# Two layers of graph attention on eight cores: the output product, layer norm, next x and next v taken by chunks of rows, and heads swapped by half

**Profiler page.** One profiled execution on the slowest core, in us unless ns is written; L12 is line 12 of the kernel. 1 busy time (PEld: TensorE's weight loads), 2 busy tenths in 40 slices (PEclk: granted clock), 3 DMA queues, 4 the chain that ended last, 5 costly groups with the idle time before them and its releaser, 6 DMA issues.

```text
span 306.4 us, 6406 instructions; the slowest of 8 cores (300.1 to 306.4 us)
## 1 busy us (share of the span) xinstructions
PE 278.2 (91%) x2180; PEld 186.3 (61%) x2180; DVE 226.4 (74%) x593; ACT 227.3 (74%) x554; POOL 107.1 (35%) x88
## 2 busy tenths in 40 slices
PE   7899997899998989779999798999899999989990
PEld 7668673667665567447676445754676745555670
DVE  1296597655787888986649748689667699999993
ACT  4447898769698984976678849359668799977842
POOL 0490967111169316385318204012213400122031
PEclk9959999999999999989999977899999999999997
DMA  7991399582292571581207829006524705628402
GB/s 180 251 235 37 84 218 217 129 198 79 49 258 50 132 195 36 140 207 67 72 2 159 185 53 210 12 3 152 124 70 98 178 0 119 160 56 187 140 0 104
DMA packets 18688, 37.12 MB, mean 121 GB/s; under 512 B 4320, under 2 KB 10208, under 8 KB 18656
## 3 DMA queue, kind: packets, MB, share of 16 engines
q1 hardware_dynamic: 18656, 36.72, 49.0%
HBM read 12.06 MB, written 1.57 MB: 44 GB/s over the span
## 4 chain that ended last, share of the span: by engine, by line
PE 59%; DVE 11%; SPq 9%; issue 7%; ACT 6%; DMA 5%; POOL 2%; ACTq 0%; DVEq 0%; POOLq 0%
PE ps_work L704 23%; PE ps_s L811 12%; SPq L478 9%; PE ps_work L819 8%; PE ps_work L850 5%; DMA moved_probs<-swapped 5%; DVE minus_s L1053 4%; PE ps_work L838 4%; ACT minus_s L953 3%; PE ps_s L789 2%; DVE swapped L1072 2%; PE ps_work L868 1%; DVE x_rows L1148 1%; ACT turned_probs L967 1%; POOL xT_lo L580 1%
## 5 line engine op out<-in xcount | busy, mean ns | idle before, releaser
L1053 DVE CUSTOM_DVE_ANT_0 minus_s<-ps_s,bias 128x512 f32<-128x512 f32 x192 | 123.2, 684 | 58.6 <-PE ps_s L811 52.1
L953 ACT ACTIVATE minus_s<-minus_s,minus_max 128x512 f32<-128x512 f32 x192 | 137.5, 719 | 37.7 <-DVE minus_max L1053 37.5
L811 PE MATMUL ps_s<-k_sb,q_sb 32*128 32x512 f32 x384 | 68.7, 665 | 1.7 <-DVE minus_max L1053 0.9
L819 PE MATMUL ps_work<-ident,minus_s 128*128 128x128 f32 x416 | 59.6, 279 | 5.1 <-ACT minus_s L953 2.3
L819 PEld LDWEIGHTS ps_work<-ident,minus_s 128*128 128x128 f32 x416 | 47.5, 142 | 25.8 <-issue 11.6
L1072 DVE STREAM_TRANSPOSE swapped<-minus_s 128x512 f32<-128x512 f32 x88 | 57.6, 688 | 4.0 <-ACT minus_s L953 3.9
L967 ACT ACTIVATE turned_probs<-ps_work 128x512 f32<-128x512 f32 x91 | 53.4, 587 | 3.9 <-PE ps_work L819 3.8
L953 ACT ACTIVATION_READ_ACCUMULATOR minus_s<-minus_s,minus_max 128x1 f32 x192 | 37.2, 194 | 0.0
L811 PEld LDWEIGHTS ps_s<-k_sb,q_sb 32*128 32x128 f32 x384 | 20.9, 190 | 23.7 <-issue 14.3
L850 PE MATMUL ps_work<-moved_probs,v_sb 128*32 128x256 f32 x352 | 23.0, 404 | 4.7 <-DMA moved_probs<-swapped 4.7
L576 POOL TENSOR_SCALAR bias<-raw 128x512 f32<-128x512 f32 x8 | 15.4, 1926 | 30.6 <-DMA raw<-in_adj_dram 17.4
(11 more groups left out here) (100 smaller groups left out, 335.4 us busy)
## 6 DMA issues: line engine op xcount, KB each, us to landing
moved_probs<-swapped SPq DMA_DIRECT2D x176, 128.0 KB, 2.5
raw<-in_adj_dram SPq DMA_DIRECT2D x7, 512.0 KB, 4.0
x_rows<-in_x_dram SPq DMA_DIRECT2D x2, 768.0 KB, 10.6
out_dram<-x_rows SPq DMA_DIRECT2D x8, 192.0 KB, 1.9
turned_probs<-in_x_turned_dram SPq DMA_DIRECT2D x3, 256.0 KB, 5.1
scratch<-in_x_turned_dram SPq DMA_DIRECT2D x1, 768.0 KB, 8.0
turned_probs<-in_L_gnn_Wv_dram SPq DMA_DIRECT2D x1, 576.0 KB, 7.8
x_rows<-in_L_gnn_Wo_dram SPq DMA_DIRECT2D x1, 576.0 KB, 7.9
```

Source lines behind the costliest of these rows:

```text
L811: pe.matmul(ps_s[:, t % GH, :], q_sb[rows, g, P * c:P * c + P], k_sb[rows, g, :], start=True, stop=True, tile_position=(HD * h, 0)).then_i ...
L819: mm = pe.transpose(to[:, P * kc:P * kc + P], probs[:, t // GH % HELD, t % GH, P * kc:P * kc + P], ident[:])
L953: act.activation(probs[:, t // GH % HELD, t % GH, :], minus_s[:, t // GH % HELD, t % GH, :], ACT.Exp, bias=minus_max[at], scale=-1.0, accu ...
L1053: dve.tensor_tensor_reduce(minus_s[:, t // GH % HELD, t % GH, :], ps_s[:, t % GH, :], bias[:, 2 * half + c, :], -1.0, BIG, ALU.add, ALU.mi ...
```

**Old kernel.**

- median of 3 runs: 305.79 us (305.14 to 306.99)
- profiled execution: 308.38 us, span of its slowest core 306.4 us
- spans of the 8 cores: 300.1 to 306.4 us
- mean granted clock, slowest core: 0.961
- TensorE matmul busy: 278.2 us (91%)
- VectorE, ScalarE busy: 226.4 us, 227.3 us (74% each)
- GpSimd busy: 107.1 us (35%)

**Task.**

```python
def layer0(x, adj):
    scale = 384 ** -0.5
    q, k, v = heads(x @ Wq0.T), heads(x @ Wk0.T), heads(x @ Wv0.T + bv0)
    scores = einsum('bqhd,bkhd->bhqk', q, k) * scale + (adj + adj)[:, None]
    scores = where(any(scores != 0, axis=-1), scores, -inf)
    out = einsum('bhqk,bkhd->bqhd', nan_to_num(softmax(scores)), v)
    return out @ Wo0.T + bo0

def layer1(x, adj):
    q, k, v = heads(x @ Wq1 + bq1), heads(x @ Wk1 + bk1), heads(x @ Wv1 + bv1)
    scores = q @ k.T / sqrt(32) + beta * adj
    scores = where(adj > 0, scores, -9e15)
    return merge(softmax(scores) @ v)

x = layernorm(x + layer0(x, adj))
x = layernorm(x + layer1(x, adj))
```

**Modification.** In layer 0's post work each chunk of 128 rows now has its own mean, deviation and layer norm, where before all four chunks had one mean step and one deviation step. The epsilon is added by GpSimd instead of VectorE. The transposing `x` for layer 1 is done by chunk of rows (four pieces of three transposes) instead of by feature block (three pieces of four), and the v product of a chunk waits for that chunk's piece alone; q and k still wait for all. The heads of a group that go by VectorE's swap are now chosen by the half of the rows (heads 0 and 1 in the first half, 2 and 3 in the second), where before it was by the chunk's parity; the count of swaps stays. The move of a unit's last group is issued at the end of that unit's DMA list, ahead of the next unit's adjacency load, instead of behind it. A k product is spread over three slots instead of two, and nearly all entries of the slot table are changed. The diff, cut to what matters:

```diff
 
 
 
-PARTS = {"x": 1, "q": 1, "k": 2, "v": 1, "n": 1, "w": 1, "r": 1, "m": 1}
+PARTS = {"x": 1, "q": 1, "k": 3, "v": 1, "n": 1, "w": 1, "r": 1, "m": 1}
...
 SCHEDULES = {
     (0, 0): [
-        ("v", "own", 0, 0), ("v", "own", 1, 1), ("v", "own", 2, 4), ("v", "own", 3, 4), ("k", "own", 1, 8),
-        ("q", "own", 1, 9), ("q", "own", 2, 13), ("k", "own", 2, 16), ("v", "next", 0, 28),
-        ("q", "next", 0, 31), ("k", "next", 0, 32), ("q", "next", 1, 32), ("v", "next", 1, 36),
-        ("v", "next", 2, 37), ("k", "next", 1, 43), ("v", "next", 3, 44)],
+        ("v", "own", 0, 0), ("v", "own", 1, 2), ("v", "own", 2, 4), ("k", "own", 1, 4), ("v", "own", 3, 5),
+        ("q", "own", 1, 9), ("q", "own", 2, 15), ("k", "own", 2, 16), ("v", "next", 0, 24),
+        ("q", "next", 0, 25), ("q", "next", 1, 28), ("k", "next", 0, 33), ("v", "next", 1, 34),
+        ("v", "next", 2, 35), ("k", "next", 1, 43), ("v", "next", 3, 45)],
     (0, 1): [
-        ("q", "own", 2, 1), ("r", "post", 0, 4), ("k", "own", 2, 12), ("r", "post", 1, 13),
-        ("r", "post", 2, 13), ("w", "post", 0, 18), ("w", "post", 1, 20), ("w", "post", 2, 21),
-        ("w", "post", 3, 22), ("x", "next", 0, 30), ("x", "next", 1, 31), ("x", "next", 2, 32),
-        ("k", "next", 0, 34), ("q", "next", 0, 36), ("v", "next", 0, 36), ("q", "next", 1, 38),
-        ("k", "next", 1, 41), ("v", "next", 1, 42), ("v", "next", 2, 46), ("v", "next", 3, 46)],
+        ("q", "own", 2, 1), ("k", "own", 2, 10), ("r", "post", 0, 11), ("r", "post", 1, 12),
+        ("r", "post", 2, 14), ("w", "post", 0, 17), ("w", "post", 1, 20), ("w", "post", 2, 21),
+        ("w", "post", 3, 22), ("x", "next", 0, 24), ("x", "next", 1, 27), ("x", "next", 2, 29),
+        ("v", "next", 0, 29), ("v", "next", 1, 29), ("x", "next", 3, 30), ("v", "next", 2, 30),
+        ("k", "next", 0, 33), ("k", "next", 1, 33), ("q", "next", 0, 35), ("q", "next", 1, 38),
+        ("v", "next", 3, 46)],
     (1, 0): [
-        ("q", "own", 2, 0), ("k", "own", 2, 4), ("r", "post", 0, 8), ("r", "post", 1, 12),
-        ("r", "post", 2, 14), ("w", "post", 0, 19), ("w", "post", 1, 20), ("w", "post", 2, 22),
-        ("w", "post", 3, 22), ("x", "next", 0, 32), ("x", "next", 1, 32), ("x", "next", 2, 32),
-        ("v", "next", 0, 35), ("q", "next", 0, 35), ("k", "next", 0, 36), ("v", "next", 1, 36),
-        ("v", "next", 2, 43), ("k", "next", 1, 45), ("v", "next", 3, 46), ("q", "next", 1, 46)],
+        ("q", "own", 2, 1), ("k", "own", 2, 1), ("r", "post", 0, 8), ("r", "post", 1, 11),
+        ("r", "post", 2, 14), ("w", "post", 0, 18), ("w", "post", 1, 19), ("w", "post", 2, 20),
+        ("w", "post", 3, 21), ("x", "next", 0, 24), ("x", "next", 1, 26), ("v", "next", 0, 27),
+        ("x", "next", 2, 27), ("v", "next", 1, 29), ("x", "next", 3, 30), ("v", "next", 2, 32),
+        ("q", "next", 0, 35), ("k", "next", 0, 36), ("k", "next", 1, 42), ("q", "next", 1, 46),
+        ("v", "next", 3, 46)],
     (1, 1): [
-        ("q", "own", 2, 3), ("k", "own", 2, 18), ("n", "post", 0, 21), ("n", "post", 1, 25),
-        ("n", "post", 2, 28), ("n", "post", 3, 30), ("m", "own", 0, 42), ("m", "own", 1, 45)],
+        ("q", "own", 2, 1), ("k", "own", 2, 16), ("n", "post", 0, 16), ("n", "post", 1, 25),
+        ("n", "post", 2, 29), ("n", "post", 3, 30), ("m", "own", 0, 41), ("m", "own", 1, 46)],
...
-NORM_SLOT = (24, 32)
-
-NORMED_SLOT = (26, 36)
-
-WEIGH_AT = (7, 11)
+NORM_SLOT = 34
+
+MEAN_AT = ((20, 21, 22, 24), (20, 21, 24, 24))
+
+NORMED_AT = ((23, 25, 27, 29), (21, 24, 26, 27))
+
+NORMED_SLOT = 36
+
+WEIGH_AT = (6, 10)
 
 O_COPY_AT = 12
...
-LAST_ON_ACT = (35, 36, 36, 39, 40, 46)
-
-HEADS = ((2, 3, 0, 1), (0, 1, 2, 3))
-
-SWAPPED = 2
+LAST_ON_ACT = (35, 36, 38, 39, 40, 48)
+
+SWAPPED = (2, 2)
...
 
     wave = t // GH
     block, c = wave // 2, wave % 2
-    return block, block // 2, block % 2, c, HEADS[c][t % GH]
+    half = block % 2
+    return block, block // 2, half, c, (t + half * SWAPPED[0]) % GH
+
+
+def in_swapped_set(t):
+
+    return t % GH < SWAPPED[t // (2 * GH) % 2]
 
 
 def swapped_on_dve(unit, t):
 
-    return t % GH < SWAPPED and moves(unit, t // (GH * C))
+    return in_swapped_set(t) and moves(unit, t // (GH * C))
...
-def chunk_of(h, half, swapped):
-
-    return 2 * half + ((h < SWAPPED) if swapped else (h >= SWAPPED))
-
-
-def row_of(h, half):
-
-    return GH * half + (h + SWAPPED) % GH
+def half_of(h, swapped):
+
+    return int((h < SWAPPED[0]) != swapped)
 
...
+        eps_added, rstd_out = signal("eps_added", C, 1), signal("rstd_out", C, 1)
...
-        per_job = {"m": (0, 0), "x": (0, G), "q": (G, G), "k": (G, G), "v": (C, C), "n": (0, C), "r": (G, 0), "w": (C, 0)}
+        per_job = {"m": (0, 0), "x": (0, C), "q": (G, G), "k": (G, G), "v": (C, C), "n": (0, C), "r": (G, 0), "w": (C, 0)}
...
-                if not starting:
-                    move_group(post, G - 1)
                 move_group(own, 0)
...
                     load_adj(nxt, 1)
+                move_group(own, G - 1)
...
-            def invert_deviation(unit, done, chunks):
-                pool.wait_ge(var_out.sem, var_out.at(unit, done))
-                pool.tensor_tensor(rstd[:, chunks], var_eps[:, chunks], pow_col[:, chunks], ALU.pow)\
+            def invert_deviation(unit, first, end, done):
+                pool.wait_ge(mean_out.sem, mean_out.at(unit, end))
+                pool.tensor_scalar(var_eps[:, first:end], mean_var[:, first:end, 1], LN_EPS, None, ALU.add)\
+                    .then_inc(eps_added.sem, 1)
+                pool.wait_ge(eps_added.sem, eps_added.at(unit, done))
+                pool.tensor_tensor(rstd[:, first:end], var_eps[:, first:end], pow_col[:, first:end], ALU.pow)\
                     .then_inc(rstd_out.sem, 1)
...
-                if post is not None:
-                    invert_deviation(post, 1, slice(0, C))
+                if post is not None and post.layer == 0:
+                    for c in range(C):
+                        invert_deviation(post, c, c + 1, c + 1)
+                elif post is not None:
+                    invert_deviation(post, 0, C, 1)
...
                 if kind == "x":
-                    if i == 0:
-                        pe.wait_ge(normed.sem, normed.at(Unit(0, unit.graph), C))
-                    for c in range(C):
-                        mm = pe.transpose(ps_job[:, P * c:P * c + P], x_rows[:, unit.graph, c, P * i:P * i + P],
+                    pe.wait_ge(normed.sem, normed.at(Unit(0, unit.graph), i + 1))
+                    for g in range(G):
+                        mm = pe.transpose(ps_job[:, P * g:P * g + P], x_rows[:, unit.graph, i, P * g:P * g + P],
                                           ident[:])
...
-                        pe.wait_ge(job_out["x"].sem, job_out["x"].at(unit, G))
+                        pe.wait_ge(job_out["x"].sem, job_out["x"].at(unit, x_parts(unit)))
...
                 elif kind == "v":
+                    if unit.layer and part == 0:
+                        pe.wait_ge(job_out["x"].sem, job_out["x"].at(unit, i + 1))
+                    elif i == 0 and part == 0:
+                        pe.wait_ge(job_out["x"].sem, job_out["x"].at(unit, G))
                     if i == 0 and part == 0:
-                        pe.wait_ge(job_out["x"].sem, job_out["x"].at(unit, G))
...
-                return seat("o", unit, g)[HD * h:HD * h + HD].rearrange("p (e c q) -> p e c q", e=2, c=2)
+                return seat("o", unit, g)[HD * h:HD * h + HD].rearrange("p (e n) -> p e n", e=2)
...
-                        of = moved_probs[:].rearrange("p a (e r) c q -> p e r c a q", e=2)
-                        mm = pe.matmul(sum_at(unit, g, h)[:, :, chunk_of(h, 0, True)], value(nth_group(unit, g), kc, h),
-                                       of[:, :, row_of(h, 0), kc], start=(kc == 0), stop=(kc == C - 1))
+                        of = moved_probs[:].rearrange("p a (h e) c q -> p h c e a q", e=2)
+                        mm = pe.matmul(sum_at(unit, g, h)[:, half_of(h, True)], value(nth_group(unit, g), kc, h),
+                                       of[:, h, kc], start=(kc == 0), stop=(kc == C - 1))
...
                 if kind == "x":
-                    act.activation(xT_hi[:, i, :], ps_job, ACT.Copy).then_inc(job_hi[kind].sem, 1)
+                    act.activation(xT_hi[:, :, P * i:P * i + P], feature_blocks(ps_job), ACT.Copy)\
+                        .then_inc(job_hi[kind].sem, 1)
...
-                dve.transpose(swapped[:, n % 2, :, row_of(h, half)].rearrange("p k c q -> p c k q"),
+                dve.transpose(swapped[:, n % 2, :, 2 * h + c].rearrange("p k c q -> p c k q"),
                               probs[:, t // GH % HELD, t % GH, :].rearrange("p (c k q) -> p c k q", c=C, k=C))\
                     .then_inc(swap_out.sem, 1)
...
                 if kind == "x":
                     dve.wait_ge(job_hi[kind].sem, job_hi[kind].at(unit, i + 1))
```

(50 more changed lines are left out.)

**Forecast.** TensorE was taken to bound the two middle units, except at handovers, where it waits. Gains of 6.2 us plus 1 us of clock, less costs of 1 and 2 us, net 4.2 us: 305.8 - 4.2 = 301.6 us, range 296.5 to 306.8.

**Effect.** Change in run time: -1.6%.

The changed kernel takes 301.72 us (median of 4 runs, 300.86 to 301.97), the kernel before 306.39 us (4 runs). The ratio is 0.9844, 95% interval 0.9801 to 0.9887: faster by 1.6%. In some executions the cores of a die ran at a lower clock and the time was up to 30 us longer; these count in the medians of the experiments, but not in the ratios and the averages.

A forecast was written before the change was run, and what follows sets the result against it.

The forecast's parts named there:

- The handover of layer 0's second unit: TensorE's waits there for the last normed row and last low part of x, 4.0 us, shrink by 3 us.
- The second handover: Same place in the next unit, where TensorE is idle 1.45 us of 8 us: 1.2 us gained.
- The moves: Last group's move queued ahead of the adjacency load and stores: 2 us of TensorE's 4.7 us of waits gained.
- The clock: TensorE's clock, at 0.69 to 0.89 of full in three stretches, gives back perhaps 1 us through fewer waits.
- The costs: 1 us for layer norm steps among the output products, 2 us for waits passed to ScalarE or VectorE.
- the way to 310 us: VectorE waits eight times about 0.8 us for GpSimd's deviations, delaying maxima, scores, exponentials: 310 us; slower by over 1%: 0.17.

**Why the prediction was right.**

The forecast was 301.6 us by a gain of 4.2 us; 301.72 us were measured, a gain of 4.7 us (ratio 0.9844, interval 0.9801 to 0.9887). **The main cause is two parts of the change that need each other: the handover of layer norm, x and v by chunks in its new slots, and the last group's move ahead of the adjacency load.** With the move alone put ahead in the kernel before, the ratio was 0.995 (305.2 us); with the move alone put back behind the load in the changed kernel it was 1.0013 (306.56 us), so the handover without it gained nothing; both give 0.9844. That the sum came within 0.2 us of the measured time is in part luck, as its terms erred in both directions.

- **The handover of layer 0's second unit, predicted 3 us of 4.0 us of TensorE's waits.** The mechanism was right, the term too large. The 2.0 us wait for the last normed row became 0.8 us and the 2.0 us wait for the last low part of x went, but the wait ahead of the first output product grew to 2.1 us from 1.2 us: in the new table that product stands one slot earlier (17), and the last of the transposes that feed it one later (14). ScalarE carries out its 192 exponentials in one order, so they time the stretches: the 32 over this handover took 54.6 us in place of 56.8 us on the mean core, 2.2 us less.
- **The second handover, predicted 1.2 us.** Too small: the same measure fell from 52.8 to 50.1 us (1.0 us of it is also there with the move alone), and the 16 exponentials behind it gained 1.5 us more. These 1.5 us come with the slot table: they are there too when the transposes wait for all chunks, and not in the old slots.
- **Chunks and slots need each other.** With the new slots, but with transposes that wait for all four chunks, the kernel took 313.4 us, 11.6 us more than the changed kernel. On the slowest core TensorE waited 1.6 us for rows and 2.5 us for low parts in the first handover and 2.8 us for low parts in the second, and VectorE and ScalarE then waited for TensorE. The new mechanisms in the old slots took 308.6 us. How the two share the gain isn't shown; together they are worth 3.5 us once the move is ahead (305.2 to 301.7 us).
- **The moves, predicted 2 us.** The forecast took TensorE's 4.7 us of waits for moved tiles on the slowest core and counted less than half of them, as not all were for a unit's last group. That reading was good: one was, of 2.27 us. What it left out is what came behind this wait: the granted clock was at its lower level, and the 32 products that had waited took 3.62 us in place of 1.93 us, so that the stretch was 4.0 us longer on this core. The load was not only bytes ahead of the move: it first waited for the last bias made from its tile. Before, the previous products with the moved tile had ended at 156.2 us and the swaps still earlier, but the move went out at 161.9 us; in the changed kernel it goes out at 158.17 us, 0.03 us behind its last swap. Alone, the move ahead gained 1.4 us on the slowest core (0.5% of the time); its removal from the changed kernel cost 4.8 us, with waits of 0.8 to 4.0 us on all eight cores near 175 us. Why it weighs more there is only partly known: taking the products with v one slot later cut these waits to 0.5 to 1.8 us, but lost as much elsewhere. The prediction also had the move pass the stores of the output, but these stood behind it before the change too. Of the three moves of a last group one passed an adjacency load; the first passed a piece of weights, and for the third the order stayed.
- **What was left out: the time is the slowest core's.** All cores run one program, yet before they ended 6.3 us apart in the profiled execution, and after 1.1 us. Over all runs the mean core gained 3.1 us and the slowest 4.6 us. The stretch in which the move is awaited took 19.9 to 23.9 us by core before, and 19.9 us on every core after. A third of the gain is this closing of the spread, and a sum over the rows of one core doesn't tell it from a gain of all cores.
- **The clock, predicted to give 1 us.** Not isolated. The low clock in the first handover is gone (0.79 to 1.00 in 128 to 136 us) and so is the one behind the 2.27 us wait; another came at 112 to 120 us (0.79), behind the 2.1 us wait for the attention's low part, and 184 to 192 us stayed low (0.69 to 0.58). The mean clock over all runs rose from 0.964 to 0.968. An estimate from these two means is 0.004 of 300 us, 1.2 us.
- **The costs, predicted 3 us, and the way to 310 us.** The feared wait of VectorE for GpSimd's deviations did not come: the eight norm steps show no wait at all, since one to five slots lie between the mean and the norm step of a chunk. (Eight waits of 0.8 us are 6.4 us, which on top of the forecast would be 308.0 us and not 310.) The costs came by other items, which the prediction had not counted. The largest is in the first unit: the v product for the next graph was moved from slot 28 to 24, where TensorE waits 1.7 us for GpSimd's last low part of x, and 32 exponentials there take 1.6 us longer (with the old slots they don't). The stretches outside the handovers lose 1.6 us more, beside 0.8 us before the 16th exponential, and by as much kernels differ that are the same there.
- **The sum was close through terms whose errors cancel:** the second handover with the stretch behind it gave more than said, the first handover less, and the moves 0.9 us on the mean core and 4.0 us on the slowest in their stretch. By the exponentials the mean core gained 7.3 us, where the forecast had 7.2 us with the clock, and lost 4.0 us, where it had 3 us; the closing of the spread made up for the rest.
- The choice of heads by half is neutral within the interval: with the choice by parity put back the kernel took 302.2 us, ratio 0.9837 beside 0.9844. The epsilon on GpSimd and the k product over three slots were not undone by themselves.

**What to carry to other kernels.**

In a DMA list that is carried out in order, look at what each entry waits for as well as at its size: put a transfer that something will soon wait for ahead of a prefetch that has its own, later condition. When a program runs on several cores and the slowest sets the time, compare the spans core by core and the stretch in which they part; a wait that was 0 to 2.3 us long, another on each core and 0.7 us in the mean, cost the slowest core 4.0 us. And a dependence made finer paid only when the table that places the work was moved with it: here each without the other was slower than the kernel before (308.6 and 313.4 us). When work is moved to an earlier slot, look up when its inputs are ready there: one product that was moved four slots ahead met a wait of 1.7 us.

**What the runs showed of the hardware.**

A wait of TensorE can cost more than its length, and need not. In the changed kernel with the move put back behind the load, the granted clock fell to its lower level in the 3.95 us wait for the moved tile, and the 32 products behind it took 3.64 us, with 1.93 us at the full clock. In the kernel before, the same happened at a wait of 2.27 us (3.62 us). But on another core of the first of these kernels a wait of 2.83 us was followed by full clock, 1.93 us for the products:

```profile
176.69 1.93 PE L870 MATMUL ps_work<-moved_probs,v_sb 128*32 128x256 f32 x32 [2.83 <-DMA moved_probs<-swapped]
```

TensorE: Matmul & The Clock Gate in the Trainium skill (Part 1: The HAM clock gate) states that a gate sets the array's clock by how busy TensorE has lately been, and the fall in the 3.95 us wait agrees. In the kernel that waits for all chunks the mean clock of the cores was 0.957, in the changed kernel 0.968.

Issuing was also a cost: the 16 moves of a group left the queue one by one, some 0.6 to 0.7 us each (11.57 us for 16 in the changed kernel, 10.01 us in the kernel before). In the changed kernel a group's last move had left the queue 11.6 us behind the group's last swap (158.14 to 169.74 us), with nothing ahead of the moves.
